# Splitting the first gate/up weight block into its own buffers during the end of the first attention, the second block later, and moving the affine step of the mixing quantisation to ScalarE

## What was changed

Block 0 gets high and low buffers of its own (GU0h, GU0l), in the place of the keys of the first attention, which are read last by its scores. ACT splits it just after its last exponentials, DVE and POOL just after. Block 1 is split by ACT after the mixing's last `offset`, by POOL after the feed-forward's layer-norm powers, and by DVE ahead of the last tile's quantisation. The multiply-add of the mixing quantisation is taken from DVE and done on ACT (`affine`), and DVE's order of the remaining passes (`clipped`) runs one tile further behind.

```diff
@@ -289,6 +289,7 @@
         QP = r("QP", [P, H0, 64], F32R)
         KP = r("KP", [P, KV0, 2 * 64], F32R)
         QT = r("QT", [P, H0 // 2, T], F32R)
+        KT_AT = r.end
         KT = r("KT", [P, KV0, T], F32R)
         WQKV_AT = r.end
         Wqkvh = r("Wqkvh", [P, KC, QKV0], F32R)
@@ -324,10 +325,13 @@
         assert r.end <= RR_AT
         GUl = r("GUl", [P, 2, KC, 2 * GW], F32R)
         GU_END = r.end
+        GU0h = at("GU0h", [P, KC, 2 * GW], F32R, KT_AT + 512)
+        GU0l = at("GU0l", [P, KC, 2 * GW], F32R, KT_AT + 512 + size([P, KC, 2 * GW], F32))
         r = region(r.end)
         INTER = r("INTER", [P, NT, FF])
         WDh = r("WDh", [P, FC, D], F32R)
         assert r.end <= top - size([P, NT, D], F32), r.end
+        assert KT_AT + 512 >= GU_END + size([P, NT, FF], F32) + size([P, 4, D], F32)
         r2 = region(r.end)
 
         WDraw = [r2("WDraw0", [P, 2, D]), at("WDraw1", [P, 2, D], F32, top - size([P, NT, D], F32))]
@@ -474,6 +478,7 @@
         c2_q = sem("c2_q")
         x_off = sem("x_off")
         xq_s = sem("xq_s")
+        xq_a = sem("xq_a")
 
 
         gu_raw = [sem("gu_raw0"), sem("gu_raw1"), sem("gu_raw2")]
@@ -1483,6 +1488,14 @@
 
             iterations(sp, A, body)
 
+        def gu_high_of(c):
+
+            return GUh[:, c % 2, :, :] if c else GU0h[:, :, :]
+
+        def gu_low_of(c):
+
+            return GUl[:, c % 2, :, :] if c else GU0l[:, :, :]
+
         block = ctx.enter_context(nc.Block())
 
 
@@ -1640,9 +1653,9 @@
             def gu_lo(c):
 
                 pool.wait_ge(gu_hi, c + 1)
-                pool.tensor_tensor(GUl[:, c % 2, 0:POOL_K, :].rearrange("p k n -> p (k n)"),
+                pool.tensor_tensor(gu_low_of(c)[:, 0:POOL_K, :].rearrange("p k n -> p (k n)"),
                                    GUraw[c % 3][:, 0:POOL_K, :, :].rearrange("p k g n -> p (k g n)"),
-                                   GUh[:, c % 2, 0:POOL_K, :].rearrange("p k n -> p (k n)").bitcast(F32),
+                                   gu_high_of(c)[:, 0:POOL_K, :].rearrange("p k n -> p (k n)").bitcast(F32),
                                    ALU.subtract).then_inc(gu_split, 1)
 
             def wd_lo(c):
@@ -1652,10 +1665,10 @@
                                    WDh[:, 2 * c:2 * c + 2, :].bitcast(F32),
                                    ALU.subtract).then_inc(wd_split, 1)
 
+            gu_lo(0)
             norm_pool(pool, LNQ)
-            gu_lo(0)
+            norm_pool(pool, LNF)
             gu_lo(1)
-            norm_pool(pool, LNF)
             for c in range(FC // 2):
                 wd_lo(c)
                 if c + 2 < GN:
@@ -1775,17 +1788,18 @@
                     outputs_hi(0)
                 if u >= 2 and (u - 2) % 3 == 0:
                     turned0_act(u - 2)
+            def gu_high(c):
+
+                act.wait_ge(gu_raw[c % 3], 16 * (c // 3 + 1))
+
+                wait(act, gu_done, 4 * (c - 1))
+                act.activation(gu_high_of(c).rearrange("p k n -> p (k n)"),
+                               GUraw[c % 3][:, :, :, :].rearrange("p k g n -> p (k g n)"),
+                               ACT.Copy).then_inc(gu_hi, 1)
+
+            gu_high(0)
             spread_act(1)
             outputs_hi(1)
-
-            def gu_high(c):
-
-                act.wait_ge(gu_raw[c % 3], 16 * (c // 3 + 1))
-
-                wait(act, gu_done, 4 * (c - 1))
-                act.activation(GUh[:, c % 2, :, :].rearrange("p k n -> p (k n)"),
-                               GUraw[c % 3][:, :, :, :].rearrange("p k g n -> p (k g n)"),
-                               ACT.Copy).then_inc(gu_hi, 1)
 
             def inner_scaled(t):
 
@@ -1805,17 +1819,27 @@
                 act.activation(X[:, t, :], X[:, t, :], ACT.Identity, bias=shift[:, t:t + 1])\
                     .then_inc(x_off, 1)
 
+            def affine(t):
+
+                act.wait_ge(ln_xn, t + 1)
+                act.activation(XN[:, t, :], XN[:, t, :], ACT.Identity, bias=quant[:, 1:2],
+                               scale=rquant[:, 0:1]).then_inc(xq_a, 1)
+
             act.wait_ge(consts, 12)
+            act.wait_ge(cb, 6)
+            affine(0)
+            affine(1)
             turn_act(act, LNQ, range(0, 1))
             offset(0)
+            affine(2)
             turn_act(act, LNQ, range(1, 2))
-            gu_high(0)
+            affine(3)
             offset(1)
             turn_act(act, LNQ, range(2, 3))
             offset(2)
-            gu_high(1)
             turn_act(act, LNQ, range(3, 4))
             offset(3)
+            gu_high(1)
 
             def token_scaled(t):
 
@@ -2054,10 +2078,10 @@
                 if n >= 4:
                     pe.wait_ge(inter, n - 3)
                 for k in range(KC):
-                    for w in (GUh, GUl):
+                    for i, w in enumerate((gu_high_of(c), gu_low_of(c))):
                         ins = pe.matmul(PS[4 + n % 4][:, 0:2 * GW], XTh[:, k, t * P:(t + 1) * P],
-                                        w[:, c % 2, k, :], start=(k == 0 and w is GUh),
-                                        stop=(k == KC - 1 and w is GUl))
+                                        w[:, k, :], start=(k == 0 and i == 0),
+                                        stop=(k == KC - 1 and i == 1))
                 ins.then_inc(gu_done, 1)
 
             def turn_iq(t):
@@ -2274,6 +2298,15 @@
                     recip0(1)
                 if u >= 2:
                     turned0(u - 2)
+            def gu_lo(c):
+
+                v.wait_ge(gu_hi, c + 1)
+                v.tensor_tensor(gu_low_of(c)[:, POOL_K:KC, :].rearrange("p k n -> p (k n)"),
+                                GUraw[c % 3][:, POOL_K:KC, :, :].rearrange("p k g n -> p (k g n)"),
+                                gu_high_of(c)[:, POOL_K:KC, :].rearrange("p k n -> p (k n)").bitcast(F32),
+                                ALU.subtract).then_inc(gu_dve, 1)
+
+            gu_lo(0)
             for i in range(2):
                 outputs_scaled(1, i)
             for i in range(2):
@@ -2291,38 +2324,31 @@
                     v.tensor_tensor(X[:, t, :], X[:, t, :], PS[4 + t], ALU.add).then_inc(x_upd, 1)
                 v.wait_ge(x_upd, 4 * phase + t + 1)
 
-            def quantised(t):
-
-                normalise(v, LNQ, t, ln_xn)
-                v.wait_ge(ln_xn, t + 1)
-                for i, (s1, s2, o1, o2) in enumerate((
-                        (rquant[:, 0:1], quant[:, 1:2], ALU.mult, ALU.add),
-                        (MAGIC, MAGIC, ALU.add, ALU.max),
-                        (MAGIC + 255.0, -(MAGIC + 128.0), ALU.min, ALU.add))):
-                    if i:
-                        v.wait_ge(xq_s, 2 * t + i)
-                    v.tensor_scalar(XN[:, t, :], XN[:, t, :], s1, s2, o1, o2)\
-                        .then_inc(xq_s if i < 2 else xn_done, 1)
+            def clipped(t):
+
+                v.wait_ge(xq_a, t + 1)
+                v.tensor_scalar(XN[:, t, :], XN[:, t, :], MAGIC, MAGIC, ALU.add, ALU.max)\
+                    .then_inc(xq_s, 1)
+                v.wait_ge(xq_s, t + 1)
+                v.tensor_scalar(XN[:, t, :], XN[:, t, :], MAGIC + 255.0, -(MAGIC + 128.0), ALU.min,
+                                ALU.add).then_inc(xn_done, 1)
 
             for t in range(NT - 1):
                 add_to_stream(0, t)
                 norm_stats(v, LNQ, t)
                 if t >= 1:
-                    quantised(t - 1)
-            turn_dve(v, LNQ, 0)
+                    normalise(v, LNQ, t - 1, ln_xn)
+                if t >= 2:
+                    clipped(t - 2)
             add_to_stream(0, 3)
             norm_stats(v, LNQ, 3)
-            quantised(2)
+            normalise(v, LNQ, 2, ln_xn)
+            clipped(1)
+            turn_dve(v, LNQ, 0)
+            normalise(v, LNQ, 3, ln_xn)
+            clipped(2)
             turn_dve(v, LNQ, 1)
-            quantised(3)
-
-            def gu_lo(c):
-
-                v.wait_ge(gu_hi, c + 1)
-                v.tensor_tensor(GUl[:, c % 2, POOL_K:KC, :].rearrange("p k n -> p (k n)"),
-                                GUraw[c % 3][:, POOL_K:KC, :, :].rearrange("p k g n -> p (k g n)"),
-                                GUh[:, c % 2, POOL_K:KC, :].rearrange("p k n -> p (k n)").bitcast(F32),
-                                ALU.subtract).then_inc(gu_dve, 1)
+            clipped(3)
 
             def token_scale(t):
 
@@ -2344,11 +2370,9 @@
                     .then_inc(xn_done, 1)
 
             turn_dve(v, LNQ, 2)
-            gu_lo(0)
             add_to_stream(1, 0)
             norm_stats(v, LNF, 0)
             turn_dve(v, LNQ, 3)
-            gu_lo(1)
             for t in range(1, NT):
                 add_to_stream(1, t)
                 norm_stats(v, LNF, t)
@@ -2357,6 +2381,7 @@
                 token_scale(t - 1)
             token_scale(NT - 1)
             token_quantised(NT - 2)
+            gu_lo(1)
             token_quantised(NT - 1)
 
             def iq_turned(t):
```

(7 more changed lines are left out.)

## The computation

```python
def _L0_xattn_ref(x1, x2, x1_scale, x1_zp, x2_scale, x2_zp):   # "mixing"
    def fake_quant(x, scale, zp):
        q = jnp.clip(jnp.round(x / s + z), 0.0, 255.0)
        return (q - z) * s
    return jnp.matmul(fake_quant(x1, x1_scale, x1_zp), fake_quant(x2, x2_scale, x2_zp))

def _L0_ffn_ref(hidden_states, w_gate, w_up, w_down):
    xq = fake_quant(hidden_states)            # per token, 8 bits
    gate = jnp.einsum('bsh,ih->bsi', xq, w_gate)
    up = jnp.einsum('bsh,ih->bsi', xq, w_up)
    inter = jax.nn.silu(gate) * up
    return jnp.einsum('bsi,hi->bsh', fake_quant(inter), w_down)

x = x + _L0_attn_ref(_layernorm(x), Wq, Wk, Wv, Wo)       # first attention
x = x + _L0_xattn_ref(_layernorm(x), ctx_4096, ...)       # mixing
x = x + _L0_ffn_ref(_layernorm(x), w_gate, w_up, w_down)  # feed-forward
...                                                       # two attentions of 32 heads, a last linear block
```

## Baseline

| | |
|---|---|
| device time, median of 3 runs | 1478.12 us (1473.66 to 1479.04) |
| the profiled execution | 1476.71 us, span 1474.9 us, mean granted clock 0.979 |
| busy in the span | PE 94%, DVE 73%, POOL 58%, ACT 47% |
| 132 to 148 us (16 us) | PE 10.89, DVE 14.40, ACT 6.29, POOL 5.45 us busy; PE clock 0.97 |
| 148 to 165 us (17 us) | PE 8.35, DVE 16.27, ACT 8.52, POOL 5.47 us busy; PE clock 0.80 |
| 165 to 176 us (11 us) | PE 11.00, DVE 5.19, ACT 6.68, POOL 0.28 us busy; PE clock 0.73 |
| ACT's idle time ahead of the first copy to RBC, at 124.32 us | 5.04 us, ended by PE |
| DVE's idle time ahead of the first product OTf (L2250), at 126.24 us | 2.31 us, ended by PE |

### Profiler output for the unedited kernel

The page is one execution under the profiler, slowest core; times in us unless marked ns, Lnnn a source line. Parts: engine busy times, 40 slices in busy tenths (PEclk is TensorE's granted clock), DMA queues, the critical chain, the costliest instruction groups (busy, mean ns, idle before and its releaser), DMA issues.

```text
span 1474.9 us, 26885 instructions
## 1 busy us (share of the span) xinstructions
PE 1388.8 (94%) x8098; PEld 1206.3 (82%) x8098; DVE 1073.5 (73%) x1920; ACT 695.6 (47%) x1391; POOL 851.1 (58%) x871
## 2 busy tenths in 40 slices
PE   6887799799999999999999999999999999999987
PEld 5555697688888888888878888989898989889875
DVE  7687785587878878788865676776767676767654
ACT  3884563444544545455533544444445353544321
POOL 3922363677756676676554674747466574747350
PEclk9999899999999999999999999999999999999998
DMA  4100352587877778787961665564747474655670
GB/s 163 51 2 15 115 190 74 159 270 246 267 220 246 242 239 260 226 268 223 300 194 54 215 205 175 180 212 138 253 129 249 142 238 146 213 164 188 190 229 29
DMA packets 200464, 269.88 MB, mean 183 GB/s; under 512 B 12594, under 2 KB 144050, under 8 KB 199890
## 3 DMA queue, kind: packets, MB, share of 16 engines
q1 hardware_dynamic: 200402, 269.12, 57.0%
HBM read 167.36 MB, written 101.71 MB: 182 GB/s over the span
## 4 chain that ended last, share of the span: by engine, by line
PE 71%; DVE 8%; issue 8%; ACT 5%; POOL 4%; DMA 3%; SPq 0%; POOLq 0%; ACTq 0%; DVEq 0%
PE bank L775 18%; PE bank L776 17%; PE bank L777 17%; PE bank L920 9%; PE bank L2058 3%; DMA moved<-PR 2%; ACT P L1737 2%; PE bank L2088 1%; PE bank L885 1%; POOL PR L1325 1%; POOL WQh L1258 1%; DVE negm L1156 1%; PE bank L1967 1%; DVE negm L1148 1%; DMA WOraw<-in_wo 1%
## 5 line engine op out<-in xcount | busy, mean ns | idle before, releaser
L1325 POOL TENSOR_SCALAR PR<-PR,lrec 128x768 f32<-128x768 f32 x256 | 243.4, 951 | 314.4 <-DVE lrec L1161 313.8
L1169 DVE STREAM_TRANSPOSE PT<-PD 128x768 f32<-128x768 f32 x256 | 248.0, 969 | 21.5 <-DMA PD<-moved 19.4
L1040 ACT ACTIVATE PR<-bank,nmx,qsc 128x768 f32<-128x768 f32 x128 | 127.0, 992 | 242.6 <-DVE nmx L1153 222.4
L1044 ACT ACTIVATE PR<-bank,negm 128x768 f32<-128x768 f32 x128 | 115.5, 902 | 194.8 <-DVE negm L1156 191.4
L920 PE MATMUL bank<-PT,V 128*128 128x256 f32 x780 | 187.1, 391 | 6.9 <-issue 6.6
L775 PE MATMUL bank<-KTh,qTh 128*128 128x512 f32 (+1 forms) x512 | 181.7, 355 | 9.8 <-ACT PR L1040 4.2
L776 PE MATMUL bank<-KTl,qTh 128*128 128x512 f32 (+1 forms) x512 | 173.1, 338 | 0.0
L777 PE MATMUL bank<-KTh,qTl 128*128 128x512 f32 (+1 forms) x512 | 172.5, 337 | 0.0
L920 PEld LDWEIGHTS bank<-PT,V 128*128 128x128 f32 x780 | 149.1, 197 | 27.4 <-issue 7.8
L1156 DVE TENSOR_REDUCE negm<-bank 128x1 f32<-128x768 f32 x128 | 120.9, 945 | 23.7 <-PE bank L777 21.6
L1211 DVE TENSOR_TENSOR PTl<-PT,PTh 128x1536 fp32r<-128x1536 f32 x63 | 129.5, 2056 | 0.9 <-ACT PTh L1059 0.3
(11 more groups left out here) (272 smaller groups left out, 3664.4 us busy)
## 6 DMA issues: line engine op xcount, KB each, us to landing
moved<-PR SPq DMA_DIRECT2D x256, 384.0 KB, 3.0
PD<-moved SPq DMA_DIRECT2D x256, 384.0 KB, 3.6
WQraw<-in_wq SPq DMA_DIRECT2D x64, 256.0 KB, 3.8
WOraw<-in_wo SPq DMA_DIRECT2D x64, 256.0 KB, 4.1
WKVraw<-in_wkv SPq DMA_DIRECT2D x16, 512.0 KB, 5.0
GUraw<-in_gu SPq DMA_DIRECT2D x8, 896.0 KB, 5.1
WDraw<-in_wd SPq DMA_DIRECT2D x7, 512.0 KB, 3.3
C2raw<-in_ctx SPq DMA_DIRECT2D x1, 2048.0 KB, 11.1
```

What stands on the lines that cost most here:

```text
L1040: act.activation(dst, src, ACT.Exp, bias=nmx[:, t % 4:t % 4 + 1], scale=qsc[:, h % 2, qt:qt + 1], accum_out=lsum[:, t % 4:t % 4 + 1]).then ...
L1044: act.activation(dst, src, ACT.Exp, bias=negm[:, t % 4:t % 4 + 1], accum_out=lsum[:, t % 4:t % 4 + 1]).then_inc(s.exp_done, 1)
L1169: v.transpose(dst.rearrange("p k (c j) -> p c k j", c=4), PD[:, t % 4, :].rearrange("p (c k i) -> p c k i", c=4, i=32))\
L1325: pool.tensor_scalar(PR[:, t % 4, :], PR[:, t % 4, :], lrec[:, t % 4:t % 4 + 1], 1.0, ALU.mult, ALU.mult).then_inc(s.pn, 1)
```

## Measured

Change in run time: -0.24%.

The changed kernel takes 1475.3 us (median of 20 runs, 1469.76 to 1479.58) against 1478.5 us of the kernel before (20 runs, 1473.66 to 1480.65). The ratio is 0.9976, with a 95% interval of 0.9965 to 0.9987: that is 3.5 us less by the ratio (3.2 us by the medians), between 1.9 and 5.2 us. The forecast was 1473.1 us, 0.34% less. The profiled span is 1474.3 us against 1474.9 us.

A forecast was written before the change was run, and what follows sets the result against it. The prediction took VectorE's nearly gapless chain to bound the mixing: 6.65 us removed, less 0.7 for hand-offs and 1.0 for GpSimd's collision, or 5 us net, giving 1473.1 us (0.34% less), range 1468.5 to 1478.5.

The forecast's parts named there:

- The sum of about 5 us: From 134 to about 168 us: 6.65 us off VectorE's chain, less 0.7 and 1.0 us given back, net 5 us.
- hand-offs between the engines: Mixing: first tile clipped a step later, each tile crossing to ScalarE and back; about 0.7 us given back.
- VectorE as the only limit of the mixing: From 134 to about 168 us: waits run through VectorE almost without a gap, so what leaves it comes off the end.
- The affine term: Mixing quantisation: four affine passes of 0.55 us leave VectorE, 2.2 us gained.
- The weight passes and the stretched rounding pass: Mixing, VectorE: two low-part weight passes gone, 2.7 us; rounding pair no longer stretched by GpSimd's low part, 1.75 us.
- The collision at the end: GpSimd's block 1 split holds up VectorE's last normalisation by about 1 us; PE waits about 1 us for tile 2.
- Half the clock in the mixing: Hand-offs thin PE's work: 26 more mixing matmuls at 0.43 instead of 0.23 us cost 5.2 us; about 1482 us total.

## Looking back

### Why the prediction was right in direction and size, and which terms were off

**The measured outcome and its cause.** The kernel takes 0.24% less (1475.3 against 1478.5 us; interval of the ratio 0.9965 to 0.9987). The main cause is that the splits of two weight blocks left the middle of the mixing: VectorE's two passes (2.7 us), the hold-up of a rounding pair beside GpSimd's pass (1.75 us), and ScalarE's two passes of 1.69 us, which take VectorE's place as the limit when it alone is relieved. From the end of the first attention (VectorE's first output product) to the first matmul of weight block 1 the kernel takes 43.79 us in place of 48.72 us, and in a second pair of profiles 43.81 in place of 48.42 us. With the affine step moved alone and the weight splits left in the middle of the mixing, the stretch took 47.36 us and the whole kernel 1477.72 us, ratio 1.0000 (0.9984 to 1.0015). Up to the point where VectorE adds the second tile of the mixing to the stream (24.82 us after that start, 29.28 us before the change), the affine move with its new order gave 0.55 us and the move of the weight splits on top of it 3.91 us. Taken the other way round, with the affine passes put back on VectorE, the splits gave 3.72 us and the affine move 0.74 us.

**The sum of about 5 us.** The prediction took 6.65 us off VectorE, less 0.7 us for hand-offs between the engines, less 1.0 us for a collision of GpSimd with VectorE at the end. The local gain measured 4.93 and 4.61 us. That the total fits so closely is luck: an overestimate of 1.5 us and a term of 1.2 us that was not in the sum nearly cancelled.

- *VectorE as the only limit of the mixing.* The sum took every pass removed as time gained: 6.65 - 0.7, or 5.95 us. Measured to the addition of the second mixing tile it is 4.46 us. This is the step that failed. VectorE now idles 2.22 us ahead of the low part of the third tile, waiting for ScalarE's copy, which waits for PE's transpose behind the first mixing tile. With the four affine passes put back on VectorE (2.2 us of work) that idle time fell to 0.62 us and the mixing grew by only 0.74 us. The affine term was mis-sized: 0.55 to 0.74 us measured, 1.1 us by an estimate for an even clock, where the sum had 2.2 less 0.7 us. The sum also had no term for ScalarE: the passes that it took over lie ahead of the copy that VectorE waits for, and with PE at its full clock VectorE still waited 1.26 us, about 0.6 us of it for ScalarE's own work, by the estimate that PE was done that much sooner. The 0.7 us for hand-offs shows in no row of its own.
- *The weight passes and the stretched rounding pass.* These were put at 2.7 and 1.75 us, 4.45 us together; moving the splits gained 3.72 and 3.91 us. In the second case the affine move had already shifted GpSimd's pass into an idle time of VectorE, so the two terms can't be told apart fully: there 2.8 us are VectorE's two passes and 1.0 us shorter waits for ScalarE, whose split of 1.69 us no longer stands ahead of the copy. ScalarE's share is read from the order in the trace; no run moved its splits alone. The rounding pair fell from 2.64 us to 0.42 and 0.43 us. The mechanism stands.
- *The collision at the end.* GpSimd's split of block 1 beside VectorE's last normalisation was forecast at about 1 us, with PE waiting as long. Measured: 1.27 instead of 0.54 us, and a wait of 0.67 us on PE. With GpSimd's split held until the last tile was quantised the pass took 0.53 us and PE's wait went; the part of the stretch that holds it fell from 13.06 to 12.31 us. This shows the cause, and that 0.75 us were left lying.
- *PE's clock in block 0.* It was not in the sum. From the quantisation of tile 2 to block 1 the kernel before needed 7.14 us at a clock of 0.79, the changed one 5.91 us at 1.00: 1.23 us gained (0.95 us in the second pair of profiles). In a kernel that differs only by eight more matmuls 20 us earlier that part took 6.58 us, so this gain is not one to count on.

**Half the clock in the mixing.** The strongest way to a slower kernel that the prediction named was that the hand-offs would thin out PE's work and cost 5.2 us in the mixing matmuls. It did not come: only the first tile's eight matmuls ran at 1.2 GHz, one every 0.43 us instead of 0.23 us, after PE had been idle for 2.41 us ahead of the second transpose, where the kernel before had about five such matmuls in the mixing in one profile and nine in the other. With eight more matmuls in that idle time they ran at 2.4 GHz, VectorE's wait fell from 2.22 to 1.26 us, and the addition of the second mixing tile came 0.95 us earlier. So 0.95 us of the wait was the clock; the other 1.26 us stayed at the full clock, with ScalarE without idle time up to the copy waited for. What the clock follows stays open: with the affine step moved alone PE was idle as long (2.42 us), and the same eight matmuls ran at 2.4 GHz with none added. The Trainium skill's page "TensorE: Matmul & The Clock Gate" (Part 1: The HAM clock gate) says that the throttled state is the default and activity releases it, and that a matmul at 1.2 GHz starts every N/1.2 ns: for 512 columns 0.427 us. The traces agree with that interval, with 0.43 us.

**The hold-up between VectorE and GpSimd.** Beside GpSimd's subtraction VectorE's normalisation from SBUF to SBUF took 1.27 us instead of 0.54 us, and it ended at 162.35 us, just behind the end of GpSimd's instruction at 162.07 us. The reduction beside the same instruction took 0.69 us, as elsewhere, and a product that reads PSUM, at 125.50 us beside GpSimd's split of block 0, 0.69 us, as in the kernel before with GpSimd idle. The Trainium skill's page "Advanced Engine Details and Errata" (VectorE Performance Modes, Mode Summary) says that the second SBUF port of VectorE is shared with GpSimd, so that two-port VectorE instructions and GpSimd's block each other. The traces agree for these instructions.

**Why the whole time shows 3 us, not 5.** The interval of the whole, 1.9 to 5.2 us, holds the local 4.6 to 4.9 us. The rest of the kernel behind block 1 took 1299.94 and 1306.57 us in two profiles of the kernel before, 1305.01 and 1302.06 us in two of the changed one: the same program differs by up to 6.6 us, and the order of the two kernels turned round. Between 255 and 270 us the granted clock was 1.00 and 0.89 before, 0.77 and 0.89 after. That something of the gain is lost later is neither shown nor shut out; two profiles each can't settle a difference of 1.5 us. The whole times alone don't tell the parts of the change apart either: with the affine passes back on VectorE the kernel took 1475.43 us, with GpSimd's last split held back 1475.48 us (one run), both beside 1475.3 us.

### What to carry to other kernels

Take passes off the busiest engine only as far as the next waits allow: look what each following instruction of that engine waits for, and how late that is, before counting a removed pass in full. Look in the same way at the engine that takes a pass over: ScalarE's affine passes lay ahead of the copy that VectorE then waited for. Here the weight passes, which nothing needed where they stood, paid; the affine passes, which only left room in front of a wait, hardly did. Put GpSimd's large SBUF work where VectorE reads PSUM, reduces or waits, and measure a change of 0.3% by a stretch with fixed ends, since the whole time of one program moves by as much by itself.

### What was not expected of the hardware

The hold-up goes both ways. In the changed kernel VectorE's split of block 0 ran from 122.93 us for 1.18 us, and a product of 64 columns on GpSimd took 1.14 us in that time, while its neighbour takes 0.29 us:

```profile
122.88 0.29 POOL L1643 TENSOR_TENSOR cs<-cos 128x64 f32<-128x64 f32 x1
123.13 1.14 POOL L1644 TENSOR_TENSOR sn<-sin 128x64 f32<-128x64 f32 x1
```

In all five profiles with this split in this place one of these small products was stretched (to between 1.05 and 1.18 us), in the three without it none (0.29 to 0.32 us). It cost nothing here, as GpSimd's next result was not waited for. And a gain of clock at one place did not add up with the next: with eight more matmuls at 140 us the first mixing tile ran at the full clock, but the last part, from 163.58 us on, took 6.58 instead of 5.91 us, as PE's clock rose later there. One profile shows it, and it may be chance.
